# Shared-expert products on another engine, and a new order of TensorE's work around an expert loop

**Profile.** One profiled execution on the slowest core, in us unless ns is written; L12 is line 12 of the kernel. 1 busy time (PEld: TensorE's weight loads), 2 busy tenths in 40 slices (PEclk: granted clock), 3 DMA queues, 4 the chain that ended last, 5 costly groups with the idle time before them and its releaser, 6 DMA issues.

```text
span 481.7 us, 10155 instructions
## 1 busy us (share of the span) xinstructions
PE 402.4 (84%) x4199; PEld 240.9 (50%) x4199; DVE 282.5 (59%) x564; ACT 148.2 (31%) x327; POOL 122.8 (25%) x209
## 2 busy tenths in 40 slices
PE   0368999488985499987998559999999998899996
PEld 0234444283432137643776235676666645565554
DVE  1757999859517242454475947888888714232212
ACT  1212111013331001110011124788887883221110
POOL 0655877440049601000230000022211231110000
PEclk9769999858999559999899557999999999799999
DMA  6698310020022589500958740653330000000101
GB/s 190 202 291 255 109 66 33 1 88 0 12 58 111 154 280 299 147 1 2 226 107 188 123 101 1 137 116 79 73 71 5 4 3 1 1 0 1 44 0 44
DMA packets 51265, 43.68 MB, mean 91 GB/s; under 512 B 5488, under 2 KB 50068, under 8 KB 51220
## 3 DMA queue, kind: packets, MB, share of 16 engines
q1 hardware_dynamic: 48700, 40.88, 32.7%
q0 software_dynamic: 608, 1.77, 1.2%
q10 hardware_dynamic: 1912, 0.39, 0.4%
HBM read 36.29 MB, written 6.45 MB: 89 GB/s over the span
## 4 chain that ended last, share of the span: by engine, by line
PE 69%; DVE 13%; DMA 6%; POOL 5%; issue 3%; ACT 2%; SPq 1%; DVEq 0%; POOLq 0%
PE PS L1324 7%; PE PS L1066 7%; PE PS L1168 6%; PE PS L1287 6%; PE PS L1183 5%; PE PS L1122 5%; PE PS L1046 3%; PE PS L885 3%; PE PS L886 3%; PE PS L887 3%; DVE MX L1589 3%; PE PS L1015 3%; DMA X<-in_x_dram 2%; PE PS L1080 2%; PE PS L961 2%
## 5 line engine op out<-in xcount | busy, mean ns | idle before, releaser
L1589 DVE TENSOR_REDUCE MX<-PS 128x4 f32<-128x1024 f32 x64 | 77.4, 1218 | 18.6 <-PE PS L1122 18.0
L768 ACT ACTIVATE R<-PS 128x512 f32<-128x512 f32 x128 | 74.0, 598 | 34.0 <-PE PS L1168 31.9
L1168 PE MATMUL PS<-R 75*32 75x256 bf16 x768 | 39.4, 286 | 7.5 <-DMA R<-MR 7.5
L478 POOL TENSOR_TENSOR RSB<-RSA,MH 128x2 f32<-128x2 f32 (+2 forms) x20 | 14.2, 712 | 116.7 <-DVE RSA L1362 61.1
L1183 PE MATMUL PS<-R 128*32 128x256 f32 x512 | 39.6, 386 | 0.9 <-ACT R L777 0.9
L1122 PE MATMUL PS<-R 72*32 72x256 bf16 x768 | 34.6, 308 | 5.0 <-DVE MX L1589 4.9
L1066 PE MATMUL PS<-R 128*128 128x256 bf16 x288 | 34.6, 281 | 4.6 <-DVE R L1564 2.6
L1324 PE MATMUL PS<-WG,R 128*128 128x256 f32 x128 | 33.4, 408 | 1.3 <-DVE R L1763 1.2
L1066 PEld LDWEIGHTS PS<-R 128*128 128x128 bf16 x288 | 28.6, 101 | 11.6 <-DVE R L1564 4.2
L1763 DVE TENSOR_TENSOR R<-PS,R 128x512 f32<-128x512 f32 x16 | 11.0, 690 | 37.0 <-ACT R L835 37.0
L502 POOL TENSOR_TENSOR R<-R 128x1024 f32<-128x1024 f32 x16 | 30.2, 1901 | 5.7 <-PE PS L887 5.7
(11 more groups left out here) (266 smaller groups left out, 709.8 us busy)
## 6 DMA issues: line engine op xcount, KB each, us to landing
R<-kparts_d SPq DMA_DIRECT2D x24, 192.0 KB
WG<-in_L_ffn_w_gate_up_dram SPq DMA_DIRECT2D x6, 704.0 KB, 9.8
R<-in_L_ffn_w_gate_up_dram SPq DMA_DIRECT2D x6, 704.0 KB, 8.3
R<-qparts_d SPq DMA_DIRECT2D x18, 192.0 KB
WD<-in_L_ffn_w_down_dram SPq DMA_DIRECT2D x6, 352.0 KB
R<-in_L_ffn_w_down_dram SPq DMA_DIRECT2D x6, 352.0 KB
R<-kpad_d SPq DMA_DIRECT2D x1, 2048.0 KB, 7.7
kparts_d<-SA SPq DMA_DIRECT2D x4, 384.0 KB, 2.5
```

The source lines that it names most:

```text
L768: act.activation(PX[:, G % 4, H % 2].rearrange("p m n -> p (m n)"), PS[:, H % 2, :], ACT.Exp, scale=sc).then_inc(p_ok, 1)
L1168: last = pe.matmul(PS[32 * j:32 * j + 32, H % 2, m * L:m * L + L], KST[b % NPLACE][0:SROWS, h, k0:k0 + 32], QST[b % NPLACE][0:SROWS, h, :] ...
L1589: dve.tensor_reduce(MX[:, 2 * (M % UN):2 * (M % UN) + 2, :].rearrange("p h m -> p (h m)"), PS[:, bk:bk + 2, :].rearrange("p a n -> p (a n) ...
```

**Old kernel.**

| what | value |
|---|---|
| time, median of 3 (lowest, highest) | 486.1 us (483.93, 488.23) |
| profiled execution: its own time, span | 483.42 us, 481.7 us |
| PE, DVE, ACT, POOL busy | 84%, 59%, 31%, 25% |
| chain that ended last: PE, DVE, DMA, POOL | 69%, 13%, 6%, 5% |

**Reference program.**

```python
# layer 0, mixture of experts, per token: 32 experts in 8 groups, 3 groups kept, 6 experts, 48 rows each
pos = cumsum(one_hot(flat_e)) - 1          # place of each pair in its expert
buf = zeros((E * C + 1, h)).at[slot].set(x[tok_idx])
gu = einsum('ech,ehf->ecf', buf[:E * C].reshape(E, C, h), w_gate_up)
g, u = split(gu, 2, axis=-1)
yb = einsum('eci,eih->ech', silu(g) * u, w_down)
out = einsum('tk,tkh->th', topk_w, yflat[slot].reshape(T, K, h))
gs, us = split(x @ ws_gate_up, 2, axis=-1)  # shared expert, 352 wide
out = out + silu(gs) * us @ ws_down
# layer 1, attention, 16 heads of 8, after rotary embedding of q and k
prob = softmax(einsum('bdhn,bdhm->bhnm', q, k) / sqrt(8))
out = einsum('oi,bin->bon', Wm, einsum('bhnm,bdhm->bdhn', prob, v)) + bm[None, :, None]
```

**Patch.** The elementwise products of the shared expert go from POOL to DVE: units 0 to 3 behind the first two one-hot tiles, 4 and 5 in tiles 1 and 2. On PE, one shared unit in place of two stands ahead of the index matmuls, unit 3 takes the place of unit 4 during the first gather, and units 4 and 5 go into tiles 0 and 1. In a tile the down product of the tile before stands ahead of the turn, and the fillers behind it; ACT's copies follow. Ahead of the attention the third query rope goes from before the first maxima to behind the second; DVE takes eight maxima in a row and the rope's steps behind them; the DMA of the maxima is issued ahead of two stacks of queries and a store. The output projection is cut into four of 32 columns.

```diff
+        SHB = (4, 2, 4, 2, 2, 2)
+        SHFREE = (0, 0, 1, 2, 4, 5)
@@ sync
+            sp.wait_ge(qp_out[1], 32)
+            maxrow(0)
+            stack(2, "q")
             qout(2)
-            sp.wait_ge(qp_out[1], 32)
-            stack(2, "q")
-            maxrow(0)
             stack(3, "q")
@@ gpsimd
-            def shared(u):
...
-                pool.wait_ge(sh_th, u + 1)
-                done(pool.tensor_tensor(SGT[0:m, u, :], SGT[0:m, u, :], ths(u)[0:m, :], ALU.mult))
-                pool.tensor_tensor(dst, dst, SGT[0:m, u, :], ALU.mult).then_inc(sh_act, 1)
-
...
-                if k == 3:
-                    for u in range(6):
-                        shared(u)
-
@@ scalar
-                b0 = 4 - 2 * (u % 2)
+                b0 = SHB[u]
...
-            for u in range(1, 5):
+            for u in range(1, 4):
                 shared(u)
...
             xbcopy(0)
-            shared(5)
             for k in range(KT0):
                 gate(k)
-                if k >= 1:
-                    atcopy(k - 1)
                 if k + 1 < KT0:
                     xbcopy(k + 1)
-            atcopy(KT0 - 1)
+                if k < 2:
+                    shared(4 + k)
+                atcopy(k)
@@ tensor
-                    pe.wait_ge(sh_bank, u - 1)
+                    pe.wait_ge(sh_bank, SHFREE[u])
...
-                        last = pe.matmul(PS[0:m, 4 - 2 * (u % 2) + half, :],
+                        last = pe.matmul(PS[0:m, SHB[u] + half, :],
...
             shared(2)
-            shared(3)
...
             last.then_inc(ixt_pe, 1)
-            shared(4)
+            shared(3)
...
-                    pe.wait_ge(sh_bank, 5)
+                    pe.wait_ge(sh_bank, 3)
...
             xb_turn(0)
-            shared(5)
             for k in range(KT0):
                 up(k)
                 if k + 1 < KT0:
                     xb_turn(k + 1)
-                if k == 5:
+                if k < 2:
+                    shared(4 + k)
+                if k >= 1:
+                    down(k - 1)
+                at_turn(k)
+                if k == 4:
                     pe.wait_ge(sh_act, 6)
                     pe.wait_ge(sh_bank, 6)
                     pe.wait_ge(ix_ok, 1)
                     for b in range(4):
                         sharedown(b)
-                if k == 7:
+                if k == 6:
                     for b in range(4, 8):
                         sharedown(b)
-                if k in (6, 8):
-                    first_pair(range(3) if k == 6 else range(3, 7))
-                if k >= 9:
+                if k == 5:
+                    first_pair(range(3))
+                if k == 7:
+                    first_pair(range(3, 6))
+                if k >= 8:
                     first_pair([k - 2])
-                at_turn(k)
-                if k >= 1:
-                    down(k - 1)
...
                     last.then_inc(mo_pe, 1)
+                if b in (3, 5):
                     pe.wait_ge(ln_ok, LN3 + b // 2)
                     rope_mm(b // 2 - 1, 2, XN, qp_pe, None, QBANK[b // 2 - 1])
             while early:
                 smax(early.pop(0))
+                if early and early[0] == 2:
+                    pe.wait_ge(ln_ok, LN3 + QC - 1)
+                    rope_mm(QC - 2, 2, XN, qp_pe, None, QBANK[QC - 2])
...
             def project(b):
                 pe.wait_ge(ot_ok, b + 1)
-                pe.matmul(PS[:, 7, 256:512], WT[:, 3, :], OT, start=True, stop=True).then_inc(wm_pe, 1)
+                for j in range(4):
+                    last = pe.matmul(PS[32 * j:32 * j + 32, 7, 256:512], WT[:, 3, 32 * j:32 * j + 32], OT, start=True, stop=True)
+                last.then_inc(wm_pe, 1)
@@ vector
             for k in range(2):
                 onehot(k)
 
+            def shared(u):
+                n2, f = divmod(u, 3)
+                m = SHF[f][1]
+                dst = SA[0:m, f, n2 * 512:n2 * 512 + 512]
+                dve.wait_ge(sh_th, u + 1)
+                done(dve.tensor_tensor(SGT[0:m, u, :], SGT[0:m, u, :], ths(u)[0:m, :], ALU.mult))
+                dve.tensor_tensor(dst, dst, SGT[0:m, u, :], ALU.mult).then_inc(sh_act, 1)
+            for u in range(4):
+                shared(u)
+
...
                     yout(k - 1)
+                if k in (1, 2):
+                    shared(3 + k)
                 if k + 2 < KT0:
                     onehot(k + 2)
...
             for M in range(EARLY):
                 rowmax(M)
-                if M >= 4 and steps:
-                    steps.pop(0)()
                 if M == UN - 1:
                     maxparts(0)
-                if M == UN:
+                    steps.pop(0)()
                     maxcopy(0)
-
+                    while steps:
+                        steps.pop(0)()
```

More of the change, by code:

```diff
@@ L559, in _ @@
                       allow_small_or_imprecise_dtypes=True).then_inc(const_ok, 1)
-            def shared(u):
-                n2, f = divmod(u, 3)
-                m = SHF[f][1]
-                dst = SA[0:m, f, n2 * 512:n2 * 512 + 512]
-                pool.wait_ge(sh_th, u + 1)
-                done(pool.tensor_tensor(SGT[0:m, u, :], SGT[0:m, u, :], ths(u)[0:m, :], ALU.mult))
-                pool.tensor_tensor(dst, dst, SGT[0:m, u, :], ALU.mult).then_inc(sh_act, 1)
             pool.wait_ge(ix_ok, 1)
```

**Predicted.** Where the change acts, the prediction took the kernel as bound by TensorE's order of work and its waits, not throughput. Routing 4, expert loop 14 and attention start 5: 486.1 - 4 - 14 - 5 = 463 us, range 454 to 473.

**Effect.** Change in run time: -5.0%.

The kernel after takes 460.4 us (median of 10; lowest 456.25) against 485.13 us before in the same runs. The ratio is 0.950, 95% interval 0.9456 to 0.9544: 24 us, 5%, are gone. The ratio leaves disturbed runs out, the medians do not. The profiled execution took 459.37 us, its span is 457.6 us.

A forecast was written before the change was run, and what follows sets the result against it.

The forecast's parts named there:

- Products out of the way of the gathers, and the down product ahead of the turn: 14 us net in the loop: Expert loop: TensorE's 6.57 us wait for tile 4's gather and the other tiles' 0.5 to 1.4 us waits go; net 14 us.
- VectorE was slowed while GpSimd multiplied; that goes: Expert loop: TensorE's 3.65 us wait for a VectorE slowed at the same time as GpSimd's products goes.
- Indices sooner, 4 us off the path; the shared units in tiles 0 and 1 neutral: Routing: index matmuls end near 129 instead of 133.0, 4 us gained; units 4 and 5 fill activation waits, roughly neutral.
- The later gather of tile 3 gives back 3 us: Expert loop: the third padded gather is issued later and shares the DMA with weights, costing 3 us.
- Attention start: 5 us: Before the first scores: rope steps between the maxima and query stacks ahead of the row of maxima go, about 5 us.
- The split projection changes nothing visible: Output projection: splitting it was to change nothing visible; no term in the sum.

**Why the prediction was right in sum, and which steps were not.**

The main cause of the 24 us is that the shared expert's twelve products left the place ahead of the gathers in GpSimd's program. Before, the gather of tile 4 was issued 17 us behind that of tile 3, and TensorE stood 6.57 us for it. With the products put back alone, the rest of the change kept, the kernel took 481.2 us instead of 460.4, 1.4% less than the kernel before instead of 5.0%, and the wait was 13.54 us. With the products on VectorE and thirty fills that nothing reads in their place, it took 478.7 us. So it was not what the products did to VectorE, but the 16 us that they stood ahead of the gathers. This part does not bring the 24 us alone: with nothing but the products moved, the kernel took 477.2 us, 1.1% less. The new order inside a tile is needed with it. Whether the products could have stayed on GpSimd, behind the gathers, was not run.

The forecast was 463 us, in a range of 454 to 473; 460.4 was measured. Step by step:

- *Products out of the way of the gathers, and the down product ahead of the turn: 14 us net in the loop.* The mechanism holds, the size was too small: 17 us for the two, less 3 for the later gather of tile 3, had been forecast. The loop, from the first gather to combining, went from 94.6 to 82.0 us, 12.7; with the shared units at their old places on TensorE, so by these two parts without the routing part, it went to 74.2, 20.4 us. Nor do the two add as the sum made them: moving the products alone gave 484 to 477 us, all the other parts without it 481, all together 460. With the products alone moved, the loop was 6.1 us shorter, about the wait that went: in the old order eight turns still stood 8.5 us in all for the activation (7.8 before), and the last tiles ran at a mean clock of 0.78, where it was 1.00 before. With the products ahead of the gathers, the better order ran into a longer wait. With only the order in the tile undone, the loop took 89.9 us.
- *VectorE was slowed while GpSimd multiplied; that goes.* It went: the weighting's first product took 1.24 us before, 0.16 us after. But it was only part of the 3.65 us wait put down to it: with the products alone moved, that wait was still 1.83 us, and the new order took the rest. The Trainium skill, "SBUF — State Buffer", section "Who interferes with whom", says that a VectorE instruction with two inputs in SBUF contends with a GpSimd instruction that reads SBUF, not with one that only writes, and that the later one blocks until the first is done. The traces agree: that product took 1.23 us beside GpSimd's products of 1.26 us, and 0.15 us beside GpSimd's fills. It was not the main cost: with the fills in place of the products the time was lost just so, and with the products back on GpSimd in the new order TensorE waited 0.3 us in the loop for the activation and 16.3 us for gathers.
- *Indices sooner, 4 us off the path; the shared units in tiles 0 and 1 neutral.* This step failed. The first gather was issued 4.3 us sooner, as forecast, but this did not carry through. With the old places of the units put back alone the kernel took 456.7 us, no slower than the 460.4 of the whole change. One unit more, 3.6 us of TensorE, now stands behind the first gather, so most of what was won ahead of it was only moved. And the sixth unit, on which GpSimd's fill and so the gather of tile 3 wait, ends later: that gather came 18.6 us behind the first one, 8.1 us with the old places.
- *The later gather of tile 3 gives back 3 us.* It stood there, as a wait of 2.62 us; it belongs to the step above, whose gain it takes away.
- *Attention start: 5 us.* From the first maxima to the first scores 5.2 us went, and 3.1 us more in combining, partly because the third rope (1.7 us) moved out of it and because its first 78 matmuls ran in 8.68 us instead of 10.34. The size was right at that point; what it is worth at the end these runs leave open. With this part undone alone the first scores came 6.5 us later and the whole took 463.4 us, 3 us more, within the intervals' overlap; the two profiled executions ended 5.9 us apart. Behind the first scores the kernel after spent 14.8 us at a mean clock of 0.77 where the kernel with the old start, like the kernel before, ran at 1.00; from the first scores to the first projection it took 37.2 us instead of 33.3. That is no price of the new start: of four other kernels with it, three took 33.1 to 34.0 us there, and only the one with the order in the tile undone took 37.2.
- *The split projection changes nothing visible.* A projection went from 0.63 to 0.43 us in the chain, and there are eight: about 1.6 us by these rows. It was not run alone.

So the sum came out because errors cancelled, which was luck. By the traces of one execution each, the units' new places brought 4.3 us ahead of the first gather and cost 7.8 in the loop (82.0 against 74.2), where 4 us of gain and 3 of loss had been forecast; and the products with the order in the tile brought 20.4 us where 17 had been. From combining to the first scores 8.3 us were won where 5 had been forecast, and 1.1 us were lost behind them.

**What to carry to other kernels.**

Before putting work on an idle engine, look at what else that engine issues: a DMA behind it in the program waits for it, here 17 to 19 us, however little the engine is busy. Parts of such a change are not to be priced one by one and added: a wait taken away is worth only as much as the order behind it can use, and a better order ahead of a wait only lengthens it. Work moved out of one gap must be followed to the gap where it lands, and to what waits for it there.

**What the runs showed of the hardware that was not expected.**

The granted clock differed between stretches of the same work. The last tiles of the loop ran at a mean clock of 0.78 with the products alone moved, and at 1.00 in the kernel before, in the same order, and in the kernel after. The second batch of scores, with TensorE busy nearly throughout, ran its first 14 us at 0.76, so partly at 1.2 GHz, in the kernel after and in the one with the order in the tile undone, and at 1.00, 2.4 GHz, in the six others, some with the old attention start and some with the new one. In all eight the batch ahead of it had run at 0.70 to 0.72. What decided between them these runs do not show.
